# A half's layer-norm statistics moved between the next tile's two VectorE operations, in the last attention layer

**Trace summary.** The page is one execution under the profiler, slowest core; times in us unless marked ns, Lnnn a source line. Parts: engine busy times, 40 slices in busy tenths (PEclk is TensorE's granted clock), DMA queues, the critical chain, the costliest instruction groups (busy, mean ns, idle before and its releaser), DMA issues.

```text
span 804.1 us, 13201 instructions
## 1 busy us (share of the span) xinstructions
PE 757.0 (94%) x3654; PEld 564.3 (70%) x3654; DVE 612.0 (76%) x1585; ACT 565.5 (70%) x1229; POOL 242.7 (30%) x299
## 2 busy tenths in 40 slices
PE   7899999999999999999998889999599999999985
PEld 4676666666666658888446567667488888888874
DVE  2767786878778866777787978644897998999994
ACT  5968696877878675665845942741399898989883
POOL 0100000000000010000204732482356777868651
PEclk7999999999999999999998999999899999999998
DMA  8530110101000000000000000010000110110001
GB/s 297 213 103 7 47 53 0 52 0 52 3 23 26 1 0 1 0 0 1 1 1 0 1 1 1 27 52 2 1 23 17 54 41 18 48 42 24 14 28 39
DMA packets 22974, 26.44 MB, mean 33 GB/s; under 512 B 1168, under 2 KB 18832, under 8 KB 22928
## 3 DMA queue, kind: packets, MB, share of 16 engines
q1 hardware_dynamic: 22928, 25.90, 9.4%
HBM read 17.50 MB, written 4.19 MB: 27 GB/s over the span
## 4 chain that ended last, share of the span: by engine, by line
PE 33%; DVE 12%; ACT 8%; issue 7%; POOL 1%; DVEq 0%; ACTq 0%; POOLq 0%
PE psS L1123 7%; PE psO L689 6%; PE psS L1208 5%; PE psS L1154 3%; PE psT L625 3%; DVE arena L811 2%; ACT H L1316 2%; PE psS L651 1%; DVE arena L804 1%; ACT arena L712 1%; ACT arena L1318 1%; PE psB L609 1%; PE psT L1133 1%; DVE bnst L1493 1%; ACT arena L770 1%
## 5 line engine op out<-in xcount | busy, mean ns | idle before, releaser
L689 PE MATMUL psO<-arena 128*128 128x256 f32 x496 | 119.1, 383 | 6.3 <-ACT arena L738 4.6
L343 PE MATMUL psO<-arena 128*128 128x512 f32 x256 | 120.2, 593 | 0.0
L456 ACT COPY arena<-psT 128x512 f32<-128x512 f32 x128 | 68.8, 591 | 54.8 <-PE psT L327 54.7
L689 PEld LDWEIGHTS psO<-arena 128*128 128x128 f32 x496 | 89.8, 190 | 22.5 <-issue 8.7
L712 ACT ACTIVATE arena<-arena,negmax 128x1024 f32<-128x1024 f32 x64 | 75.1, 1174 | 31.4 <-DVE negmax L811 31.4
L984 POOL TENSOR_SCALAR negmax<-rowmax 128x1 f32<-128x1 f32 x64 | 12.8, 201 | 271.4 <-DVE rowmax L536 271.4
L530 DVE SCALAR_TENSOR_TENSOR arena<-psS,G 128x1024 f32<-128x1024 f32 x64 | 77.8, 1216 | 19.0 <-PE psS L294 15.2
L811 DVE CUSTOM_DVE_ANT_0 arena<-arena,G 128x1024 f32<-128x1024 f32 x64 | 89.0, 1391 | 0.0
L536 DVE CUSTOM_DVE_ANT_0 arena<-psS,arena 128x1024 f32<-128x1024 f32 x64 | 78.4, 1225 | 11.2 <-DVE arena L530 8.6
L461 ACT ACTIVATE arena<-arena,negmax 128x1024 f32<-128x1024 f32 x64 | 74.5, 1164 | 1.7 <-POOL negmax L984 1.7
L625 PE MATMUL psT<-ident,arena 128*128 128x128 f32 x512 | 67.4, 275 | 8.1 <-ACT arena L770 6.6
(11 more groups left out here) (190 smaller groups left out, 1506.7 us busy)
## 6 DMA issues: line engine op xcount, KB each, us to landing
arena<-xt_dram SPq DMA_DIRECT2D x8, 512.0 KB, 4.4
X<-adj_dram SPq DMA_DIRECT2D x4, 1024.0 KB, 10.2
X<-adjt_dram SPq DMA_DIRECT2D x4, 1024.0 KB, 8.1
X<-x_dram SPq DMA_DIRECT2D x8, 512.0 KB, 3.8
arena<-X SPq DMA_DIRECT2D x8, 512.0 KB, 2.9
out_dram<-arena SPq DMA_DIRECT2D x16, 256.0 KB, 2.3
wl2S<-wl_dram SPq DMA_DIRECT2D x1, 192.0 KB, 9.2
w1tS<-w1t_dram SPq DMA_DIRECT2D x1, 128.0 KB, 10.9
```

The costliest lines, as they stand in the source:

```text
L343: mm = nc.tensor.matmul(psO[:], hN[:, q, m, 0:C], PT[:, hq, m, :], start=(m == 0), stop=(m == NT - 1))
L689: mm = nc.tensor.matmul(o, hN[:, q, m, 0:C], PT[:, pair // 2, m, pair % 2 * 2 * P:(pair % 2 + 1) * 2 * P], start=(m == 0), stop=(m == NT - 1))
```

**Old kernel.**

| | us |
|---|---|
| measured time, median of 3 (lowest to highest) | 805.61 (803.85 to 805.93) |
| the profiled execution's own time | 805.84 |
| its span | 804.1 |
| busy over the whole span: PE, DVE, ACT, POOL | 757.0, 612.0, 565.5, 242.7 |
| one steady batch of the last layer, 716.57 to 743.75 | 27.18 |
| busy in it: PE, DVE, ACT, POOL | 26.69, 25.19, 24.39, 20.89 |
| one leak on DVE | 1.25 to 1.28 |
| one mask-and-reduce on DVE with POOL quiet | 1.21 to 1.25 |
| statistics of one half on DVE, L578 and L582 | 0.87 and 0.38 |

**Computes.**

```python
def _layernorm(x, axis=-1, eps=1e-05):
    m = jnp.mean(x, axis=axis, keepdims=True)
    v = jnp.var(x, axis=axis, keepdims=True)
    return (x - m) / jnp.sqrt(v + eps)

def _L3_gnn_ref(h, adj_matrix, W, a):              # h: (8, 1024, 128)
    Wh = jnp.einsum('bnf,fo->bno', h, W)
    s1 = Wh @ a[:128, 0]
    s2 = Wh @ a[128:, 0]
    e = s1[:, :, None] + s2[:, None, :]
    e = jnp.where(e >= 0, e, 0.2 * e)              # leaky relu
    e = jnp.where(adj_matrix[None] == 0, -jnp.inf, e)
    attention = jax.nn.softmax(e, axis=-1)
    return jnp.einsum('bij,bjo->bio', attention, Wh)

x = _layernorm(x + _L3_gnn_ref(x, adj, W, a), axis=-1)
```

**Modification.** The statistics of half 0 move from step 3 (behind the mask-and-reduce) to step 4, between the leak and the mask-and-reduce. Those of half 1 move in the same way from step 7 to step 0 of the next batch. The logarithm and exponential on ACT move from steps 2 and 6 to 3 and 7, and there from ahead of the copies of the turned tile to behind them. The refinements move from steps 4 and 0 to 5 and 1, and POOL's normalization from steps 5 and 1 to 6 and 2. The closing calls for batch B are lengthened to fit.

```diff
 # last_act, body
                     if k.prev and r in (1, 3):
                         pair(b - 1, 2 + r // 2, k.index)
-                    if k.prev and r in (2, 6):
-                        ln_exp(b * 2 - 2 + r // 6, r // 6)
                     if k.prev and r == 0 or k.cur and r >= 1:
...
                             nc.scalar.copy(PT[:, t // HT, half * HT:(half + 1) * HT, t % HT * P:(t % HT + 1) * P],
                                            v4(psT[half][:])).then_inc(A["pt_done"], 1)
+                    if k.prev and r in (3, 7):
+                        ln_exp(b * 2 - 2 + r // 7, r // 7)
 # last_dve, body
                         nc.vector.scalar_tensor_tensor(T[:, r % 4, :], psS[p][:], scol[:, p, r, 0:1], U3[r % 4],
                                                        ALU.add, ALU.min).then_inc(A["leak_done"], 1)
+                    if k.prev and r == 4:
+                        dve.wait_ge(A["res_ok"], b * 2 - 1)
+                        half_stats(dve, A, Y, b * 2 - 2, 0)
+                    if k.before_prev and r == 0:
+                        dve.wait_ge(A["res_ok"], b * 2 - 2)
+                        half_stats(dve, A, Y, b * 2 - 3, 1)
                     if k.cur and r >= 1 or k.prev and r == 0:
...
                                                            A["w_done"], 1)
-                    if k.prev and r in (3, 7):
-                        h = r // 7
-                        dve.wait_ge(A["res_ok"], b * 2 - 1 + h)
-                        half_stats(dve, A, Y, b * 2 - 2 + h, h)
...
-                    if k.before_prev and r == 0:
+                    if k.before_prev and r == 1:
                         half_refine(dve, A, b * 2 - 3, 1)
-                    if k.prev and r == 4:
+                    if k.prev and r == 5:
                         half_refine(dve, A, b * 2 - 2, 0)
 # POOL, l3
-                    if k.before_prev and r == 1:
+                    if k.before_prev and r == 2:
                         half_norm(k.b * 2 - 3, 1)
-                    if k.prev and r == 5:
+                    if k.prev and r == 6:
                         half_norm(k.b * 2 - 2, 0)
 # ACT, closing part
-            l3(Batch(B, B // 2, 0, B), range(7))
+            l3(Batch(B, B // 2, 0, B), range(NT))
 # DVE, closing part
-            l3(Batch(B, B // 2, 0, B), (0,))
+            l3(Batch(B, B // 2, 0, B), range(2))
```

**Forecast.** PE and DVE were taken as nearly level, busy 26.69 and 25.19 of 27.18 us a batch. Six batches saving 0.4 us (2.4 us), against 0.85 us lost in closing, gave 1.6 us less: 804.0 us, range 799.5 to 808.5.

**Effect.** New time over old: 1.0148, so slower.

The changed kernel takes 816.4 us (median of 4, 815.76 to 818.07) against 804.73 us for the kernel before on the same chip: a ratio of 1.0148, 95% interval 1.0132 to 1.0164. (A ratio is estimated from all the runs, and so is not exactly the quotient of two medians.) It is slower by 1.5%, where 0.2% faster was forecast, and outside the range of 799.5 to 808.5 us. A loss of over 0.3% had been given a chance of 0.24.

What follows compares the result with a forecast made beforehand.

Steps and rivals of the forecast that it cites:

- A leak in front of the statistics covers the wait for the residual add: Half 1's statistics on DVE: a 1.27 us leak placed ahead would cover their 1.16 us wait a batch for POOL's add.
- The normalization of half 0 gets ahead of the residual add of half 1: On POOL: 2.71 us of normalization between the bounds delays the add from 699.12 to near 701.6; statistics wait about 1.3 us.
- The reductions of tile 4 and tile 0: On DVE: they come 0.9 and 0.8 us earlier, feeding the later exponential and saving PE 0.4 us in each of six batches.
- The closing piece: At the very end: half 0's logarithm moves behind the last pair copy, half 1's rows start near 797.1, costing 0.85 us.
- The strongest way to slower: POOL's add keeps 2.30 us, tile 7's reduction comes 1.0 us later in seven batches, PE lacks slack: near 810 us.

**Why the prediction was wrong.**

**The main cause is a wait that the prediction did not look for in the steady batches: VectorE's refinement waits for ScalarE's logarithm and exponential.** In these traces ScalarE takes its operations in program order. The change puts these two small operations (0.5 us) into the step of tiles 3 and 7, behind that tile's exponential and the copies. The tile's reduction itself now comes behind the statistics on VectorE, so ScalarE, with the statistics' result at hand and idle for 1.84 us, waits for the reduction, works off 3.26 us of other operations and takes the logarithm 5.25 us after the statistics ended (0.04 us before the change). VectorE then stands 1.64 us at half 0 and 0.72 us at half 1 of a batch: 23.3 us in all, against 1.2 us. The wait that the change removed, the statistics' for GpSimd's residual add, was 9.4 us. With the two small operations ahead of the exponential and nothing else altered, 1.7 us of wait were left and the kernel took 806.03 us, 1.0014 of before, instead of 1.0148. With them ahead of the tile copies alone, it took 809.42 us (1.0059). That shows the cause and most of its size. The size includes one effect of the late refinement besides the wait: its last operation meets a GpSimd operation and takes 0.98 us instead of 0.17, and with the two small operations ahead of the exponential it took 0.17 us again.

Point by point:

- *A leak in front of the statistics covers the wait for the residual add (1.16 us a batch).* Right in kind. With the statistics' new place, the logarithm at the head of the next step, and refinement and normalization as before, the kernel took 802.29 us, 0.9965 of before, the batch fell from 27.32 to 26.58 us, and that wait from 9.4 to 1.1 us. With the statistics put back and all else changed it took 822.68 us, 1.0226, slower than the whole change.
- *The normalization of half 0 gets ahead of the residual add of half 1, and gives that gain back.* Right, though hidden in the changed kernel, where the refinement's wait comes earlier and leaves the add time to finish. With the logarithm moved ahead of the exponential it can be seen: the add takes 1.27 us beside an idle VectorE, as assumed, and the statistics wait 1.28 us, where 1.3 was predicted. Putting refinement and normalization back to their old steps on top of that was worth 0.5%. The Trainium skill, SBUF — State Buffer, section "SBUF: two separate sides", calls the port pair of VectorE and GpSimd an exclusive lock, which a VectorE operation with two SBUF inputs contends for against a GpSimd operation that reads SBUF, and which the one that starts first keeps for its whole length. The trace agrees that one of the two is stretched: in the changed kernel the add took 2.24 us where a mask-and-reduce, which reads two SBUF operands, had started 0.56 us before it, and with VectorE idle it took 1.27 us in the kernel with the logarithm moved. But the recorded starts do not tell which one: once in the changed kernel the mask-and-reduce again started 0.55 us ahead, and there the add took 1.27 us and the mask-and-reduce 2.93.

```profile
732.37 1.66 DVE L817 CUSTOM_DVE_ANT_0 arena<-arena,G 128x1024 f32<-128x1024 f32 x1
...
732.93 2.24 POOL L1058 TENSOR_TENSOR arena<-arena,X 128x512 f32<-128x512 f32 x1
...
761.25 2.93 DVE L817 CUSTOM_DVE_ANT_0 arena<-arena,G 128x1024 f32<-128x1024 f32 x1
...
761.80 1.27 POOL L1058 TENSOR_TENSOR arena<-arena,X 128x512 f32<-128x512 f32 x1
```

- *The reductions of tile 4 and tile 0, no longer behind a refinement, come 0.8 to 0.9 us earlier and free 0.4 us a batch on PE.* This is the step that failed. It put no wait ahead of the refinement, which holds only if the logarithm's result is ready when the reduction ends, as it was before the change. Instead the refinement stops for 2.36 us a batch. The next leak comes behind the refinement's wait, ScalarE's exponentials wait 28.5 us for VectorE instead of 16.1, the pair copies behind them come late, and PE waits for these 13.1 us instead of 4.3. The batch is 1.6 us longer instead of 0.4 us shorter. The 0.4 us were too much even without that stop: with the logarithm moved ahead of the exponential a batch took 27.42 us against 27.32.
- *The closing piece costs 0.85 us, because the logarithm of half 0 stands behind the last pair copy.* Right: from the last pair copy to half 1's rows it is 2.03 us (804.09 to 806.12) instead of 1.28 (794.93 to 796.21), 0.75 us more (the prediction's own times, 797.1 and 796.21, make 0.89 and not 0.85). With the logarithm ahead of the exponential it is 1.28 us again. The prediction followed ScalarE's order here, and did not do the same in the batch.
- *The strongest way to slower, about 810 us, by a residual add of 2.30 us.* Wrong mechanism. The add does take 2.24 us in most batches of the changed kernel, but the statistics never wait for it there.

The sum as it should have gone, along VectorE's stream, for one middle batch of each kernel (27.18 us before, 29.03 after, 1.85 us more; the mean of five is 1.63):

- The refinement stops for 0.72 and 1.64 us, and the 1.16 us wait for the add goes: 1.20 us more.
- The last operation of half 0's refinement takes 0.98 us instead of 0.17: 0.81 us more.
- The eight mask-and-reduces take 11.94 us instead of 11.67: 0.27 us more. The two behind the statistics now run beside GpSimd's bounds (1.94 us each), but others no longer do (the longest before took 2.20 us).

That makes 2.28 us where 1.85 was measured. The 0.4 us between them are not accounted for line by line.

**What to carry to other kernels.**

When a producer is moved by a step, walk the whole chain through every engine's order again: what stands ahead of the consumer on its own engine, and what that in turn waits for. Here 0.5 us of small operations sat behind an exponential whose input had itself been delayed by the very statistics they served; at the head of the step, where ScalarE was idle, they left 1.7 us of wait instead of 23.3. When a result lies ready 1.8 us early, that slack is a number to carry into the sum, and a move has to be charged against it.

**What was not expected of the hardware.**

A tiny operation can be stretched by a long one of GpSimd: the last of the refinement's five operations on 128x4 elements (L877) takes 0.98 us where a bound started 0.16 us ahead of it, and 0.16 us at half 1, where GpSimd is idle. It reads two operands from SBUF. The rows of the changed kernel:

```profile
727.68 1.14 POOL L1078 TENSOR_SCALAR arena<-dinvb,arena 128x1024 f32<-128x1024 f32 x1 [5.69 <-ACT arena L744]
727.84 0.98 DVE L877 SCALAR_TENSOR_TENSOR nbias<-mv,rstd 128x4 f32<-128x4 f32 x1
```

The operation ends at 728.82, together with GpSimd's bound. At the next batch's half 0 it is the same: 0.89 us, ending at 757.70, where a bound ran from 756.55 to 757.69. So a tiny operation's bad moment costs about 0.8 us a batch, about a third of the 2.28 us in the sum above.
